# The 2-D convolution as in-projection and diagonal products, and the term x*D added by TensorE

**Profile.** The page is one execution under the profiler, slowest core; times in us unless marked ns, Lnnn a source line. Parts: engine busy times, 40 slices in busy tenths (PEclk is TensorE's granted clock), DMA queues, the critical chain, the costliest instruction groups (busy, mean ns, idle before and its releaser), DMA issues. The chain is left out here.

```text
span 1211.9 us, 12930 instructions; the slowest of 8 cores (1201.3 to 1211.9 us)
## 1 busy us (share of the span) xinstructions
PE 958.6 (79%) x3722; PEld 353.1 (29%) x3722; DVE 921.5 (76%) x1272; ACT 706.2 (58%) x1395; POOL 683.8 (56%) x394
## 2 busy tenths in 40 slices
PE   0789798998898898998898875654379499959993
PEld 0223122222222222222222210100067355545541
DVE  4101999989989989989989999998256367625785
ACT  0255775785785785785785684352145335426783
POOL 5002687887887887887787888876411033300222
PEclk9999899999999999999999995775689889879995
DMA  8016889779889789888777678882266892184011
GB/s 215 0 39 158 195 209 203 180 202 211 175 204 202 180 200 210 179 203 197 172 214 201 174 200 201 208 201 55 65 204 157 185 201 106 54 180 79 1 53 52
DMA packets 81990, 191.66 MB, mean 158 GB/s; under 512 B 10496, under 2 KB 42368, under 8 KB 80608
## 3 DMA queue, kind: packets, MB, share of 16 engines
q1 hardware_dynamic: 79120, 176.07, 62.4%
q10 hardware_dynamic: 2800, 14.77, 3.5%
HBM read 155.15 MB, written 35.65 MB: 157 GB/s over the span
## 5 line engine op out<-in xcount | busy, mean ns | idle before, releaser
L818 POOL TENSOR_TENSOR p<-h,c_t 128x1024 f32<-128x1024 f32 x192 | 452.3, 2357 | 149.0 <-DVE h L800 138.9
L800 DVE TENSOR_TENSOR_SCAN h<-da,hst,ps_x 128x512 f32<-128x512 f32 x384 | 468.9, 1263 | 0.0
L643 ACT ACTIVATE da<-dtb,a_neg 128x512 f32<-128x512 f32 x384 | 254.5, 712 | 139.7 <-DVE h L800 95.2
L792 DVE TENSOR_TENSOR ps_x<-ps_x,b_t 128x512 f32<-128x512 f32 x384 | 245.4, 685 | 109.5 <-PE ps_x L423 109.5
L423 PE MATMUL ps_x<-dx_stack,xsel 128*128 128x512 bf16 x384 | 125.6, 411 | 97.3 <-DVE h L800 96.2
L423 PE MATMUL ps_y<-p,ysel 128*32 128x512 f32 x768 | 117.3, 688 | 4.9 <-POOL p L818 4.9
L423 PE MATMUL ps_pp<-early_x 128*128 128x512 f32 x252 | 119.4, 605 | 0.0
L423 PEld LDWEIGHTS ps_x<-dx_stack,xsel 128*128 128x128 bf16 x384 | 25.8, 99 | 247.8 <-DVE h L800 183.3
L1329 POOL TENSOR_TENSOR early_x<-early_x,mix_coef 128x384 f32<-128x384 f32 x33 | 33.0, 999 | 114.1 <-DVE early_x L1305 114.1
L1427 POOL TENSOR_TENSOR b_out<-b_t,b_o 96x512 f32<-96x512 f32 x16 | 20.9, 1308 | 114.1 <-DVE b_o L1568 106.1
L423 PE MATMUL ps_y<-early_x 128*64 128x512 f32 x252 | 61.3, 617 | 12.4 <-ACT early_x L758 12.4
(11 more groups left out here) (188 smaller groups left out, 1557.6 us busy)
## 6 DMA issues: line engine op xcount, KB each, us to landing
dtb<-dt_rows SPq DMA_DIRECT2D x192, 512.0 KB, 7.6
dx_rows<-dx_parts SPq DMA_DIRECT2D x24, 384.0 KB, 3.9
dx_stack<-dx_rows SPq DMA_DIRECT2D x72, 128.0 KB, 4.2
dt_rows<-dt SPq DMA_DIRECT2D x96, 64.0 KB, 6.6
b_at<-spectrum SPq DMA_DIRECT2D x6, 768.0 KB, 18.9
b_dd<-spectrum_back SPq DMA_DIRECT2D x12, 384.0 KB, 11.8
dft_fwd<-in_dft ACTq DMA_DIRECT2D x1, 4224.0 KB, 20.3
b_t<-bc_rows SPq DMA_DIRECT2D x8, 512.0 KB, 8.4
```

What stands on the lines that cost most here:

```text
L643: ins = nc.scalar.activation(da[:, sv % NDA, j, :], dtb[:, sv % NDT, j, :], ACT.Exp, scale=a_neg[:, 2 * sv + j:2 * sv + j + 1])
L792: nc.vector.tensor_tensor(bu[:, j, :], bu[:, j, :], b_t[:, par, b, :], ALU.mult)\
L800: ins = nc.vector.tensor_tensor_scan(h[:, s % NH, j, :], decay[:, j, :], bu[:, j, :], hst[:, 2 * s + j:2 * s + j + 1], ALU.mult, ALU.add)
L818: return nc.gpsimd.tensor_tensor(out, a, b, op)
```

**Timings so far.**

| | before |
|---|---|
| median of 3 runs | 1247.95 us (1203.41 to 1250.84) |
| the profiled execution's own time | 1213.74 us |
| its span, slowest core (all cores) | 1211.9 us (1201.3 to 1211.9) |
| busy PE, DVE | 958.6 us (79%), 921.5 us (76%) |
| busy ACT, POOL | 706.2 us (58%), 683.8 us (56%) |

**Task.**

```python
# x: (16, 96, 64, 64) normalized; DI = 192, state size 16, L = 4096
x_in, x_gate = split(einsum('bhwc,ec->bhwe', x, in_proj_w))      # 96 -> 2*192
x_act = silu(depthwise_conv3x3(x_in, conv2d_w, padding='SAME'))
xm, z = split(x_act @ m_in_proj_w.T)                             # 192 -> 2*192
xm = silu(causal_depthwise_conv1d(xm, c1_w) + c1_b)
dt_r, Bm, Cm = split(xm @ xp_w.T)                                # 12, 16, 16
dt = softplus(dt_r @ dt_w.T + dt_b)
h[t] = exp(dt[t] * A) * h[t-1] + dt[t] * xm[t] * B[t]            # per channel and state
y[t] = sum_n h[t, n] * C[t, n] + xm[t] * D
out = ((y * silu(z)) @ m_out_proj_w.T * silu(x_gate)) @ out_proj_w.T
```

**Change tried.** The 2-D convolution becomes two steps: the in-projection of the chunk with its halo (660 columns in two halves of 330, `in_proj`), which ACT copies to `xi`, and then the 9 taps as products with 64x64 diagonal matrices (`taps`, now 27 diagonals made on the host), two or four of them on different rows and columns of the PE array. The normalization goes into the in-projection's weights: the scale by DVE into `w_in`, the shift as a 97th row, which meets a row of `x_halo` that is 1 inside the image; ACT's normalization of `xin` goes away. The setup waits for four loads only; the other weights are waited for in run -1. The term x*D: PE adds `ddiag` times `xs` to `ps_y` behind the sum over the states, and ACT copies `ps_y` to `xs`, in place of DVE's update. The convolution lies in other units than before, and the last silu of the convolution (`xa1`) moves from unit 0 of the next run to unit 23.

```diff
-        taps = early_x[:, 0:9 * DI].rearrange("p (t c) -> p t c", t=9)
+        taps = early_x[:, 0:27 * 64].rearrange("p (n t c) -> p n t c", n=3, t=9)
...
+        xi = early_delta[:, 9 * TC - 2 * HALO:].rearrange("p (i n) -> p i n", i=2)
+        w_in = sb("w_in", [128, 2, 2, DI])
...
-                sp.wait_ge(s_w, 13 * 16)
...
-                pool.wait_ge(taps_in, 2 * 16)
-                for t in range(9):
-                    nc.gpsimd.tensor_tensor(taps[0:C, t, :], taps[0:C, t, :], win[:, :], ALU.mult)
...
-                dve.wait_ge(s_w, 13 * 16)
-                for n in range(3):
-                    for k in range(3):
-                        for at in (slice(0, 64), slice(64, 128)):
-                            nc.vector.tensor_scalar(cdiag[at, n, k, :], ident[at, at], cols[at, n, k:k + 1], None, ALU.mult)
+                dve.wait_ge(zeroed, 1)
+                nc.vector.tensor_copy(shift[:, :, C], nb).then_inc(V.sem, 1)
+                dve.wait_ge(s_w, 4 * 16)
+                for b in range(B):
+                    nc.vector.tensor_scalar(w_in[0:C, b, :, :].rearrange("c h m -> c (h m)"), w_raw, rs[:, b:b + 1], None,
+                                            ALU.mult)
...
@@ tensor
-                CONV_FROM = 13
-                CONV_AT = [0, 2, 5, 8, 11, 14, 16, 18, 20, 22, 24, 27]
-                LEAD_IN_FROM = 8
-                LEAD_IN_AT = [0, 3, 6, 9, 12, 15, 18, 21, 24, 27]
-                def conv_product(r, par, n):
...
-                    if tile < 2:
-                        ins = mm(banks[tile], taps[:, tap, 0:128], window(tile), tap == 0, tap == 8)
-                    else:
-                        for b in range(2):
-                            ins = mm(banks[2][64 * b:64 * b + 64], taps[:, tap, 128:DI], window(b), tap == 0, tap == 8)
+                CONV_FROM = 14
+                CONV_AT = [0, 1, 2, 7, 11, 12, 14, 17, 19, 21]
+                LEAD_IN_FROM = 1
+                LEAD_IN_AT = [0, 1, 2, 2, 3, 5, 7, 8, 10, 11, 12, 14, 16, 19, 21]
+                def in_proj(c, par, n):
...
+                    for hf in range(2):
+                        at = slice(hf * HALO // 2, (hf + 1) * HALO // 2)
+                        for to, b, ch in {0: ((0, 0, 0),), 1: ((0, 1, 64), (64, 1, 0)), 2: ((0, 0, 128), (64, 1, 128))}[n]:
+                            size = 128 if n == 0 else 64
+                            ins = mm(out[to:to + size, hf, 0:HALO // 2], w_in[0:C + 1, b, 0, ch:ch + size],
+                                     xin[0:C + 1, par, b, at], True, True)
...
+                def conv_part(r, par, n):
...
+                        src = window(0, tap // 3, tap % 3, slice(0, ROWS))
+                        for swap in range(2):
+                            for half in range(2):
+                                rows, to = 64 * half, 64 * (half ^ swap)
+                                ins = mm(banks[2 + swap][to:to + 64, swap * TC // 2:(swap + 1) * TC // 2],
+                                         taps[rows:rows + 64, 2, tap, :],
+                                         src[rows:rows + 64, swap * ROWS // 2:(swap + 1) * ROWS // 2, :],
+                                         tap == 0, tap == 8)
...
+                    for tile in range(2):
+                        src = window(1 - tile, tap // 3, tap % 3, slice(0, ROWS))
+                        for half in range(2):
+                            rows, to = 64 * half, 64 * (half ^ tile)
+                            ins = mm(banks[tile][to:to + 64], taps[rows:rows + 64, tile, tap, :], src[rows:rows + 64],
+                                     tap == 0, tap == 8)
...
@@ tensor, the sum over the states
-                                         p[:, (sv + g // 2) % NPR, g % 2, :], quad == 0, quad == 3)
+                                         p[:, (sv + g // 2) % NPR, g % 2, :], quad == 0, False)
+                            if quad == 3:
+                                for half in range(2):
+                                    at = slice(64 * half, 64 * half + 64)
+                                    ins = mm(ps_y[at, (3 * pv + tile) % 2, :], ddiag[at, tile // 2, :], xs[at, pv, tile, :],
+                                             False, True)
...
@@ scalar
+                LEAD_IN_SPLIT_AT = {12: ("hi0", "hi1", "mid0"), 15: ("hi2",), 17: ("mid1",), 19: ("mid2",)}
                 RAW_AT = 18
+                COPY_AT = {14: ("xi2",), 15: ("xi0",), 18: ("xi1",)}
...
+                    nc.scalar.activation(xa[:, 2, first], banks[2][:, first], ACT.Copy)
+                    nc.scalar.activation(xa[lower, 2, second], banks[3][upper, second], ACT.Copy)
+                    nc.scalar.activation(xa[upper, 2, second], banks[3][lower, second], ACT.Copy).then_inc(AX.sem, 1)
...
+                        for tile, at, mine in ((0, 11, S), (1, 19, S), (2, 3, post)):
+                            if s == at and mine:
+                                rr, pv = (r, par) if tile < 2 else (r - 1, 1 - par)
+                                wait(act, y_summed, rr * (UN // 2) + 4 * (tile + 1))
+                                nc.scalar.activation(xs[:, pv, tile, :], ps_y[:, (3 * pv + tile) % 2, :], ACT.Copy)\
+                                    .then_inc(y_out, 1)
...
-                            xrows = xin[0:C, par, :, :].rearrange("c b (h w) -> c b h w", w=W + 2)
-                            for b in range(2):
-                                for part, (y0, y1) in enumerate(((0, 1), (1, ROWS + 1), (ROWS + 1, ROWS + 2))):
-                                    at = xrows[:, b, y0:y1, 1:W + 1]
-                                    ins = nc.scalar.activation(at, at, ACT.Identity, bias=coefcol[:, b, part, 1:2],
-                                                               scale=coefcol[:, b, part, 0:1])
...
@@ vector
-                        for tile, at, mine in ((0, 11, S), (1, 19, S), (2, 3, post)):
-                            if s == at and mine:
-                                rr, pv = (r, par) if tile < 2 else (r - 1, 1 - par)
-                                wait(dve, y_summed, rr * (UN // 2) + 4 * (tile + 1))
-                                nc.vector.scalar_tensor_tensor(
-                                    xs[:, pv, tile, :], xs[:, pv, tile, :], cols[:, tile, 4:5],
-                                    ps_y[:, (3 * pv + tile) % 2, :], ALU.mult, ALU.add).then_inc(y_out, 1)
```

More of the change, by code:

```diff
@@ L165, in _ @@
                 sp.dma_start(gmat, w["group_mean"]).then_inc(gn_const, 16)
[L166 to L170, removed]
+                sp.dma_start(xin[0:C + 1, 0, :, :], xin_v[0, 0]).then_inc(xin_in[0], 16)
+                sp.dma_start(taps[:, :, :, :].rearrange("p n t c -> p (n t c)"), w["taps"]).then_inc(taps_in, 16)
+                todo = [(wm, "wm"), (wswap, "wswap"), (cols, "cols"), (cdiag, "cdiag"), (ddiag, "ddiag"), (keep, "keep"), (xpw, "xpw"),
+                        (dtw, "dtw"), (wmo, "wmo"), (wout, "wout"), (ysel, "ysel")]
                 for tile, name in todo:
@@ L173, in _ @@
                     flat = tile[:] if len(tile.shape) == 2 else tile[:].rearrange(f"p {dims} -> p ({dims})")
-                    sp.dma_start(flat, w[name]).then_inc(s_w, 16)
-                sp.wait_ge(s_w, 13 * 16)
+                    sp.dma_start(flat, w[name]).then_inc(s_late, 16)
+                    if name == "wswap":
+                        sp.dma_start(xin[0:C + 1, 1, :, :], xin_v[0, 1]).then_inc(xin_in[1], 16)
             @block.gpsimd
@@ L180, in _ @@
                 nc.gpsimd.memset(hst[:, :], 0.0)
+                nc.gpsimd.memset(shift, 0.0).then_inc(zeroed, 1)
                 nc.gpsimd.memset(dx_stack[:, :, :, :], 0.0)
[L182 to L188, removed]
-                pool.wait_ge(taps_in, 2 * 16)
-                for t in range(9):
-                    nc.gpsimd.tensor_tensor(taps[0:C, t, :], taps[0:C, t, :], win[:, :], ALU.mult)
+                nc.gpsimd.memset(xh[:, :, :], 0.0)
             @block.vector
@@ L242, in _ @@
                 nc.tensor.matmul(ps_y[0:C, 1, 0:B], gmat, vv, start=True, stop=True).then_inc(summed_gn, 1)
+                wait_step(pe, V, 0, "shift")
+                pe.wait_ge(s_w, 4 * 16)
+                for b in range(B):
+                    nc.tensor.matmul(ps_x[0:C + 1, 0, b, 0:2 * DI], shift[:, b, :], w_raw, start=True, stop=True)\
+                      .then_inc(shifted, 1)
             @block.scalar
             def _(act):
-                act.dma_start(taps[0:C, :, :], w["conv"].to_broadcast([C, 9, DI])).then_inc(taps_in, 16)
-                act.dma_start(win[:, :], w["win"]).then_inc(taps_in, 16)
+                act.dma_start(w_raw[:, 0:DI], w["win"]).then_inc(s_w, 16)
+                act.dma_start(w_raw[:, DI:2 * DI], w["wgate"]).then_inc(s_w, 16)
                 act.dma_start(a_neg[:, :], w["a_log"]).then_inc(s_w, 16)
+                act.dma_start(xsel_f32, w["xsel"]).then_inc(s_w, 16)
                 nc.scalar.preload_act_table_set("natural_log_exp_and_others")
@@ L260, in _ @@
```

(145 more changed lines are left out.)

43 lines of the change are left out of this document (12 added, 31 removed).

**Predicted.** DVE was taken to bound the scan stage, its idle time being waits for a nearly full PE, with PE unhidden in the lead-in. 16.6 + 12 + 19 = 48 us off 1213.7 gave about 1166 us, range 1130 to 1208.

**Outcome.** Change in run time: +8.6%.

The changed kernel takes 1307.25 us (median of 4 runs, 1306.23 to 1309.1); the ratio to the kernel before is 1.0856, 95% interval 1.0829 to 1.0883.

The account below looks back on a forecast made before the run.

Parts of the forecast that it names:

- DVE's update: Scan stage: DVE, the limiting engine, loses its update of xs, 16.6 us.
- the sum: Whole kernel: 16.6 + 12 + 19 = 48 us off 1213.7, about 1166 us.
- The strongest other side: Runs: ACT's program order makes DVE wait 2 us at some nine places per run, 144 us, ending at 1310; slower 0.05.
- The lead-in's term: Ahead of the scan: first convolution 7 us earlier and 10 less 2 shorter, second perhaps 4; about 19 us.
- Half of DVE's waits for PE: Scan stage: of DVE's 25.2 us waiting for PE's broadcast into ps_x, half taken as gone, 12 us.
- both terms of the scan stage: Scan stage: DVE's lost update of xs, 16.6 us, and half its waits for PE, 12 us.
- PE's saving: Convolution per run: 25.4 to 15 us, saving 10; D products return 2.6; PE falls from 84 to about 77 of 95.

Follow-up runs that it names:

- the convolution alone: Changed kernel with xin loads split into 96 rows and 1 row, x*D put back to DVE's update; 1177.22 us, ratio 0.9710 to the kernel before.

**Why the prediction was wrong, and where the time went.**

The main cause: the load of the convolution's input, which the change made 97 rows high in place of 96 (a row of ones below the image's 96 channels), went over a single one of the 16 DMA engines. Inside the runs its packets took 24.1 to 26.2 us one after the other, in place of 2.8 to 4.6 us. With this load split into 96 rows and 1 row and nothing else altered, the changed kernel took 1169.84 us in place of 1307.25; the kernel before with 97 rows in six of its eight loads took 1314.88 us, in place of some 1208. Each of the six loads inside the runs held up the loads of dt behind it, so that ACT waited some 20 us for its decays and DVE 14 to 19 us for ACT; the two in the setup held up the weights and the end of the setup.

By stages of the profiled executions (the scan stage is from the first multiplication by B to the end of the last scan; slowest core of each, differences of rows of the timelines):

| us | before | changed | changed, load split | split, and DVE's update back | before with 97 rows |
|---|---|---|---|---|---|
| lead-in | 118.1 | 129.9 | 98.2 | 98.5 | 120.1 |
| scan stage | 723.6 | 817.7 | 704.0 | 718.0 | 829.2 |
| behind it | 370.2 | 359.6 | 361.7 | 360.2 | 359.3 |

The load costs 31.7 us in the lead-in and 113.7 in the scan stage. All eight cores agree: their scan stages took 720.0 to 723.6 us before, 811.9 to 818.3 changed, 704.0 to 707.7 with the load split, 714.9 to 718.0 with DVE's update back too, and 823.2 to 829.2 before with 97 rows. Behind the scans the change does nothing that these runs show: the kernel before with 97 rows has the old code there and takes 359.3 us too, so some 10 of the 370.2 us belong to that one execution.

Point by point:

- That DVE's update would go was right, and DVE does bound most of the scan stage: with the load split it is busy 89.7 to 91.9 of 95 us. The step that failed: the sum took the loads as they were. That all of DVE's idle time is waiting for PE describes the kernel before; the diff's `xin[0:C + 1]` is in none of the terms, so its price was put at nothing without a reason. It was 137 us (1307.25 to 1169.84). The convolution of the lead-in was to start 7 us earlier and started 24 us later (61.57 against 37.33 us).
- The strongest other side, 1310 us by ACT waiting in program order at nine places per run for 2 us each, hit the number and missed the mechanism. With the load split the whole program order stays and DVE waits 4.9 us for ACT in all. A time that comes out as some rival said is not evidence for that rival; here the two were told apart by changing the load alone.
- The lead-in's term, 19 us, was right in its sum once the load was out of the way: 118.1 to 98.2, 20 us. Its parts were not, so there is luck in it: the first convolution started 9.4 us earlier and not 7 (at 27.91 us), PE was through with it 4.0 us sooner and not 8, and the remaining 6.5 us, for which 4 were taken, lie behind it.
- DVE's update, 16.6 us: with the update put back the scan stage is longer by 14.0 us between the slowest cores, but by some 11 between the medians of the eight cores, and the whole kernel by 8.0 us (1177.22 against 1169.24). Part goes back into waits: 4.9 us for ACT's states in place of 0.8. Why the rest is missing stays open.
- Half of DVE's waits for PE, 12 us: with the load split they fall from 25.2 to 14.8 us, 10.4 us less, and with the convolution alone to 19.7 us, by which the scan stage goes from 723.6 to 718.0. So the term was nearly met, but by both halves of the change together, and 6.0 us of new waits for ACT and POOL stand against it. For both terms of the scan stage, 28.6 us, the trace gives back 19.6 (723.6 to 704.0).
- PE's saving was too large. Between 125 and 790 us lie six convolutions in either kernel; less the gates' 23.4 us their products take 115.4 us in place of 154.4, which is 19.2 against 25.7 for each, 6.5 us less and not 10. The in-projection took 4.1 us and not 3.3, tiles 0 and 1 took 9.5 and not 7.7, the third tile 5.8 and not 3.9, and the D products 3.5 us per run and not 2.6. PE was to fall from 84 to 77 us of 95 and stayed at 84. The four 64x64 products side by side did cost 0.43 us at full clock, as was read from those of the 1-D convolution (the 72 records in 7.96 us below come to the same); but the third tile's taps often run at half clock, on average 478 ns where one takes 380 at full clock and 640 to 670 at half.

The last point in rows, all of the changed kernel with the load split: 18 steps of four products of the first two tiles in the lead-in, PE busy in 95 us of the scan stage, then products of the third tile's taps, all of one shape (two into each of two banks are side by side, one bank is shown):

```profile
40.36 7.96 PE L427 MATMUL ps_pp<-early_delta,early_x 64*64 64x512 f32 x72 [0.82 <-ACT early_delta L824]
220.00:315.00 95.00, 84.06 (x457) 23.58 (x460) 89.68 (x102) 73.25 (x131) 78.71 (x42) 0.96 0.75 198
...
333.56 0.67 PE L427 MATMUL ps_y<-early_delta,early_x 64*64 64x256 f32 x2
333.98 0.67 PE L427 MATMUL ps_y<-early_delta,early_x 64*64 64x256 f32 x2
...
338.62 0.38 PE L427 MATMUL ps_y<-early_delta,early_x 64*64 64x256 f32 x2
338.84 0.38 PE L427 MATMUL ps_y<-early_delta,early_x 64*64 64x256 f32 x2
```

The granted clock in their time (the last three numbers of a row are clock, DMA share, GB/s):

```profile
328.00:330.00 2.00, 0.79 (x6) 0.34 (x3) 2.00 (x2) 2.00 (x6) 1.21 (x1) 1.00 1.07 287
330.00:332.00 2.00, 1.39 (x6) 0.54 (x4) 2.00 (x4) 2.00 (x6) 1.76 (x1) 1.00 1.05 311
...
334.00:336.00 2.00, 2.00 (x24) 1.36 (x20) 2.00 (x4) 1.92 (x4) 2.00 (x1) 0.50 1.00 252
...
338.00:340.00 2.00, 2.00 (x36) 1.12 (x32) 2.00 (x3) 0.00 (x0) 2.00 (x2) 1.00 1.04 332
```

From one start to the next it is 0.42 us at clock 0.50 (1.2 GHz) and 0.22 us at 1.00 (2.4 GHz). Ahead of the slow ones PE was busy 2.2 of 4 us; 1.22 us of its idle time was a wait for ACT's copy of the in-projection. So a convolution in two steps brings waits onto PE that the single step did not have (7.3 us between 125 and 790 us for these copies, where the products of the single step had none), and the clock takes back part of what was saved. That the clock explains the whole of the missing 3.5 us per convolution is not shown.

Against the kernel before, the two intended halves together are worth 3.6% (ratio 0.9637, 0.9552 to 0.9721), 1169.84 us. That this is near the predicted 1166 us is in part luck: of the 48 us between the two profiled executions 19.9 lie in the lead-in, 19.6 in the scan stage, where 28.6 were forecast, and 8.5 behind the scans, where the change does nothing; between the medians of the runs behind the ratio it is 39 us (1208.5 to 1169.24).

**What to carry to other kernels.**

Read a diff's loads as closely as its arithmetic: a row more or less changes over how many DMA engines a transfer is spread, and the price (some 16 us on the bounding engine for each 500 KB load here) does not come from the bytes: 112 rows have 15% more of them and cost nothing that was measured. Pad the row count to a multiple of 16 (here 112) or load the odd row by itself; both gave 1170 us. When a wait is new, look at the DMA share while it lasts: 0.06 says that one engine of sixteen works.

**What the hardware showed that was not expected.**

- The 97-row load ran on one engine whatever else was idle: 25 to 27 GB/s while the others had nothing to do, and less beside their traffic, 26.2 us for the 500.2 KB of the load shown. 96 rows took 2.8 to 4.6 us.
- It also holds up the issuing queue: the issue of the next load took 12.63 to 16.90 us behind the six loads inside the runs and 23.52 and 21.31 us in the setup, against 0.57 to 1.58 us and 0.37 us with the load split. By this the setup block ended some 34 us later (PE's first product of the convolution at 61.57 in place of 27.91 us), though the weights that waited in the queue were needed by nobody in it.
- The delay outlasts the load: a `dtb` load to 128 partitions, which was issued directly behind the odd load, had not landed 33 us after the odd load's issue. From 366.48 us, when the odd load's last packet was through, one engine alone was still moving packets of `dtb`; the 15 others had been idle since some 364 us.
- 112 rows in one load (577.5 KB) land in 11.1 us from the issue (9.3 to 20.4); of 97 rows (500.2 KB) the last packet was through 31.7 us after the issue in the load shown.
